# Graph attention: logits issued a slot ahead, heads' operands by two transfers, softmax totals from the exponentials

**Trace summary.** One profiled execution on the slowest core, in us unless ns is written; L12 is line 12 of the kernel. 1 busy time (PEld: TensorE's weight loads), 2 busy tenths in 40 slices (PEclk: granted clock), 3 DMA queues, 4 the chain that ended last, 5 costly groups with the idle time before them and its releaser, 6 DMA issues. The chain is left out here.

```text
span 1665.4 us, 40034 instructions
## 1 busy us (share of the span) xinstructions
PE 1374.2 (83%) x9480; PEld 1186.3 (71%) x9481; DVE 1120.6 (67%) x4532; ACT 971.5 (58%) x2389; POOL 560.3 (34%) x877
## 2 busy tenths in 40 slices
PE   2999979998478888888888888878888499999950
PEld 1777779998257766767676777767777489999950
DVE  3999856665478888888888888866655444444425
ACT  1666646664277777777777777744444244444433
POOL 3887621111211111111111100017767545555540
PEclk9999989999589999999999999979998899999985
DMA  7322110000100000000000000033111322222239
GB/s 215 101 89 88 63 30 1 0 0 1 43 15 15 15 15 16 14 15 14 15 14 15 14 15 15 2 127 70 44 41 40 67 64 70 71 70 71 70 85 252
DMA packets 94616, 82.57 MB, mean 50 GB/s; under 512 B 11062, under 2 KB 79030, under 8 KB 94390
## 3 DMA queue, kind: packets, MB, share of 16 engines
q1 hardware_dynamic: 75302, 57.71, 12.4%
q0 software_dynamic: 8704, 17.91, 3.4%
q10 hardware_dynamic: 10512, 5.90, 1.4%
HBM read 56.50 MB, written 24.20 MB: 48 GB/s over the span
## 5 line engine op out<-in xcount | busy, mean ns | idle before, releaser
L880 PE MATMUL c_po<-c_V,c_ET 128*128 128x129 f32 x2048 | 279.9, 280 | 86.0 <-DVE c_z L685 83.6
L880 PEld LDWEIGHTS c_po<-c_V,c_ET 128*128 128x128 f32 x2048 | 249.4, 191 | 109.2 <-DVE c_z L685 67.7
L787 ACT ACTIVATE c_E<-c_L,c_shift 128x256 f32<-128x256 f32 x512 | 234.1, 511 | 1.4 <-DVE c_shift L740 1.4
L774 ACT COPY c_ET<-c_pe 128x512 f32<-128x512 f32 x256 | 149.3, 584 | 145.0 <-PE c_pe L103 143.7
L1514 ACT ACTIVATE e_hT<-e_ph,e_b 128x256 f32<-128x256 f32 x288 | 120.8, 471 | 170.1 <-PE e_ph L1544 168.6
L652 DVE CUSTOM_DVE_ANT_0 c_L<-c_pk,c_mask 128x256 f32<-128x256 f32 x512 | 208.5, 410 | 13.7 <-PE c_pk L838 13.7
L659 DVE SCALAR_TENSOR_TENSOR c_L<-c_L 128x512 f32<-128x512 f32 x256 | 175.3, 685 | 7.7 <-PE c_pk L838 3.3
L749 POOL TENSOR_TENSOR c_ve<-c_mv,lneps 128x2 f32<-128x2 f32 x32 | 16.3, 510 | 475.7 <-DVE c_mv L731 475.7
L1496 POOL DMA_INDIRECT rows_out<-e_y,e_to x144 | 140.4, 975 | 57.2 <-issue 57.2
L685 DVE SCALAR_TENSOR_TENSOR c_z<-c_po,c_inv,c_z 128x128 f32<-128x128 f32 x448 | 155.3, 347 | 2.2
L103 PEld LDWEIGHTS c_pe<-ident,c_E 128*128 128x128 f32 x1024 | 123.7, 142 | 45.8 <-issue 41.0
(11 more groups left out here) (220 smaller groups left out, 2626.0 us busy)
## 6 DMA issues: line engine op xcount, KB each, us to landing
e_xg<-rows_in SPq DMA_DIRECT2D x72, 129.0 KB
a_AT<-in_adjT SPq DMA_DIRECT2D x32, 256.0 KB, 2.7
WC<-in_WrT SPq DMA_DIRECT2D x32, 256.0 KB, 2.8
c_AN<-in_adj SPq DMA_DIRECT2D x32, 256.0 KB, 2.7
f_y<-rows_out SPq DMA_DIRECT2D x16, 512.0 KB, 6.1
X<-in_x SPq DMA_DIRECT2D x8, 512.0 KB, 7.3
c_head_keys<-c_qkT SPq DMA_DIRECT2D x256, 1.5 KB
out<-X ACTq DMA_DIRECT2D x8, 512.0 KB, 4.4
```

The costliest lines, as they stand in the source:

```text
L774: act.copy(ET[w % 2][:, :], p_e[w % 2][:, :]).then_inc(e_sb, 1)
L787: act.activation(E[par(g)][:, t, h, :], L[par(g)][:, t, h, :], ACT.Exp, bias=shift[par(g)][:, n:n + 1]).then_inc(exped, 1)
L880: mm = nc.tensor.matmul(p_o[i % 2][:, c:c + D + 1], ET[w % 2][:, (2 * k + m) * P:(2 * k + m + 1) * P], V[par(g)][:, m, n % HEADS, :], star ...
```

**Timings so far.**

- median of three executions: 1666.63 us (1666.51 to 1670.59)
- the profiled execution's own time: 1667.06 us
- span of the trace: 1665.4 us
- busy share TensorE, VectorE, ScalarE, GpSimd: 83%, 67%, 58%, 34%
- graph attention, from the first statistics to the last weighing: about 423 to 1105 us
- granted TensorE clock, mean: 0.946

**Reference program.**

```python
def _L1_gnn_ref(feats, adj_mat, fc_w, fc_b, q_w, q_b, k_w, k_b, fp_w, fp_b):   # HEADS = 8, dim = 128
    feat_proj = (feats @ fc_w + fc_b).reshape(bs, n, HEADS, dim).transpose(0, 2, 1, 3)
    q = feat_proj @ q_w + q_b
    k = feat_proj @ k_w + k_b
    logits = q + jnp.swapaxes(k, -1, -2)
    masked = logits + (1.0 - adj_mat[:, None]) * NEG
    masked = jax.nn.leaky_relu(masked, negative_slope=0.01)
    attn = jax.nn.softmax(masked, axis=-1)
    out = attn @ feat_proj
    out = out.transpose(0, 2, 1, 3).reshape(bs, n, HEADS * dim)
    out = out @ fp_w + fp_b + feats
    return jax.nn.sigmoid(out)
...
x = x + _L1_gnn_ref(_layernorm(x, axis=-1), adj, ...)
```

**Modification.** Three things, in one edit. First, the logits of head w+1 are issued in subslot w, ahead of the transposes, and those of head 0 of the next graph in subslot 7; VectorE weighs ahead of the maxima of a subslot, and the splitting of queries and keys moves one subslot earlier. Second, the queries' operand gets a copy per head, and each operand of a graph is filled by one transfer which reads the 24 rows with a broadcast over the heads, in place of eight and three transfers; the rows of queries and keys lie packed together for it, and ScalarE fills the constant part of the wider operand once. Third, each exponential accumulates its row sum into `total`, one reciprocal per graph inverts all 16, and the column of ones in `V` with its column in the products is gone.

```diff
+def query_row(b, k):
+    return (2 * b * PARTS + k) * HEADS
+def key_row(b, k):
+    return ((2 * b + 1) * PARTS + k) * HEADS
...
-        queriesT = two("c_queriesT", [P, NODES], BF16)
+        queriesT = two("c_queriesT", [P, HEADS, NODES], BF16)
-        V = two("c_V", [P, TILES, HEADS, D + 1])
+        V = two("c_V", [P, TILES, HEADS, D])
+        total = two("c_total", [P, TILES * HEADS])
-        HEAD_MOVES = HEADS + PARTS
+        HEAD_MOVES = 2
@@ sync
-                        own = 2 * HEADS * par(g)
-                        for h in range(HEADS):
-                            sp.dma_start(head_keys[par(g)][h:h + 65:32, h, :], qkT[own + h:own + h + 65:32, :]).then_inc(headed[par(g)], 16)
-                        for k in range(PARTS):
-                            row = 32 * k + HEADS
-                            sp.dma_start(queriesT[par(g)][row:row + HEADS, :], qkT[own + row:own + row + HEADS, :]).then_inc(headed[par(g)], 16)
+                        for to, first in ((queriesT, query_row(par(g), 0)), (head_keys, key_row(par(g), 0))):
+                            own = slice(first, first + PARTS * HEADS)
+                            sp.dma_start(to[par(g)][own, :, :], qkT[own, :].unsqueeze(1).to_broadcast([PARTS * HEADS, HEADS, NODES])).then_inc(headed[par(g)], 16)
@@ vector
-                    def invert(g, i):
+                    def invert(g):
                         if g:
-                            first, end = GROUPS[i]
-                            dve.wait_ge(attended, count(g, 8, (end + 1) // 2))
-                            if i == 0:
-                                dve.wait_ge(weighted, count(g, 16, back=2))
-                            totals = p_o[i % 2][:, 0:(end - first) * (D + 1)].rearrange("p (h d) -> p h d", d=D + 1)[:, :, D]
-                            dve.reciprocal(inv[par(g)][:, first:end], totals).then_inc(inverse, 1)
+                            dve.wait_ge(exped, count(g, 16))
+                            dve.wait_ge(weighted, count(g, 16, back=2))
+                            dve.reciprocal(inv[par(g)][:, :], total[par(g)][:, :]).then_inc(inverse, 1)
                     def weigh(g, n):
-                                dve.wait_ge(inverse, count(g, 6, i + 1))
+                                dve.wait_ge(inverse, count(g, 1))
+                                dve.wait_ge(attended, count(g, 8, (GROUPS[i][1] + 1) // 2))
...
-                        invert(g, i)
+                        if w == 2:
+                            invert(g7)
                         if not g and w:
                             leak(w - 1)
+                        weigh(g, n)
                         maxima(w, 0)
-                        weigh(g, n)
-                        if g and w:
-                            leak(w - 1)
...
                         weigh(g, n + 1)
+                        maxima(w, 1)
...
+                        if g and w:
+                            leak(w - 1)
+                        if n + 2 < end:
+                            weigh(g, n + 2)
...
-                        maxima(w, 1)
...
-                        if n + 2 < end:
-                            weigh(g, n + 2)
@@ scalar
+                                act.wait_ge(inverse, count(g, 1, back=2))
...
-                                act.activation(E[par(g)][:, t, h, :], L[par(g)][:, t, h, :], ACT.Exp, bias=shift[par(g)][:, n:n + 1]).then_inc(exped, 1)
+                                act.activation(E[par(g)][:, t, h, :], L[par(g)][:, t, h, :], ACT.Exp, bias=shift[par(g)][:, n:n + 1],
+                                               accum_out=total[par(g)][:, n:n + 1]).then_inc(exped, 1)
@@ tensor
-                    def logits(h):
-                        if g := g5:
+                    def logits(g, h):
+                        if g:
...
-                                mm = nc.tensor.matmul(p_k[h % 2][:, t * NODES:(t + 1) * NODES], queriesT[par(g)][:, t * P:(t + 1) * P],
+                                mm = nc.tensor.matmul(p_k[h % 2][:, t * NODES:(t + 1) * NODES], queriesT[par(g)][:, h, t * P:(t + 1) * P],
                                                       head_keys[par(g)][:, h, :], start=True, stop=True)
...
-                                    mm = nc.tensor.matmul(p_o[i % 2][:, c:c + D + 1], ET[w % 2][:, (2 * k + m) * P:(2 * k + m + 1) * P],
+                                    mm = nc.tensor.matmul(p_o[i % 2][:, c:c + D], ET[w % 2][:, (2 * k + m) * P:(2 * k + m + 1) * P],
                                                           V[par(g)][:, m, n % HEADS, :], start=(m == 0), stop=(m == 1))
                     for w in range(8):
+                        logits(*((g5, w + 1) if w < 7 else (g4, 0)))
                         turn(w)
-                        logits(w)
...
                         if w:
                             attend(w - 1)
                         if w % 2 == 0:
                             value_rows(w // 2)
@@ gnn1_weights, scalar
+            def _(act):
+                act.wait_ge(picks, PICKS)
+                for b in range(2):
+                    act.copy(queriesT[b][:, :, :], pick_key[b][:, :].unsqueeze(2).to_broadcast([P, HEADS, NODES]))
```

More of the change, by code:

```diff
@@ L1 @@
+import itertools
 from contextlib import ExitStack
@@ L559, in gnn1 @@
         part2 = sb("c_part2", [P, 1])
-        queriesT = two("c_queriesT", [P, NODES], BF16)
+        queriesT = two("c_queriesT", [P, HEADS, NODES], BF16)
         head_keys = two("c_head_keys", [P, HEADS, NODES], BF16)
-        V = two("c_V", [P, TILES, HEADS, D + 1])
-        gnn1_weights(nc, outer, values_w, qk_w, qk_c, out_c, minus, part1, part2, queriesT, head_keys, V, raw, raw_in)
+        V = two("c_V", [P, TILES, HEADS, D])
+        gnn1_weights(nc, outer, values_w, qk_w, qk_c, out_c, minus, part1, part2, queriesT, head_keys, raw, raw_in)
         AN = two("c_AN", [P, TILES, NODES])
@@ L674, in weigh @@
                             t, i = n // HEADS, group_of(n)
-                            c = (n - GROUPS[i][0]) * (D + 1)
+                            c = (n - GROUPS[i][0]) * D
                             if n == GROUPS[i][0]:
-                                dve.wait_ge(inverse, count(g, 6, i + 1))
+                                dve.wait_ge(inverse, count(g, 1))
+                                dve.wait_ge(attended, count(g, 8, (GROUPS[i][1] + 1) // 2))
                             if n % HEADS == 0:
@@ L708, in body @@
                         weigh(g, n + 1)
+                        maxima(w, 1)
+                        if w == 5 and (h := g0):
+                            for t in range(TILES):
+                                dve.bn_aggr(mv[par(h)][:, t, :], st[par(h)][:, t, :]).then_inc(stats, 1)
+                        if g and w:
+                            leak(w - 1)
+                        if n + 2 < end:
+                            weigh(g, n + 2)
                         if w == 2:
@@ L713, in body @@
                                     dve.bn_stats(st[par(h)][:, t, :], x[:, t * D:(t + 1) * D]).then_inc(stats, 1)
[L714 to L718, removed]
+                        if w == 2 and (h := g3) and par(h):
+                            dve.wait_ge(split, pairs(h, 5, 2))
+                            dve.scalar_tensor_tensor(out=rest[:, :], in0=part[:, :], scalar=part1[:, 0:1], in1=rest[:, :],
+                                                     op0=ALU.mult, op1=ALU.add).then_inc(split, 1)
+                        if w == 3 and (h := g3) and par(h):
                             dve.wait_ge(split, pairs(h, 5, 4))
@@ L727, in body @@
                             dve.scalar_tensor_tensor(out=x, in0=th[par(h)][:, :], scalar=0.5, in1=x, op0=ALU.mult, op1=ALU.add).then_inc(added, 1)
-                        maxima(w, 1)
-                        if w == 5 and (h := g0):
-                            for t in range(TILES):
-                                dve.bn_aggr(mv[par(h)][:, t, :], st[par(h)][:, t, :]).then_inc(stats, 1)
-                        if n + 2 < end:
-                            weigh(g, n + 2)
                     if g := g5:
@@ L784, in body @@
                                 act.wait_ge(e_turned, count(g, 8, back=2))
+                                act.wait_ge(inverse, count(g, 1, back=2))
                             for n in (2 * w, 2 * w + 1):
                                 t, h = n // HEADS, n % HEADS
-                                act.activation(E[par(g)][:, t, h, :], L[par(g)][:, t, h, :], ACT.Exp, bias=shift[par(g)][:, n:n + 1]).then_inc(exped, 1)
+                                act.activation(E[par(g)][:, t, h, :], L[par(g)][:, t, h, :], ACT.Exp, bias=shift[par(g)][:, n:n + 1],
+                                               accum_out=total[par(g)][:, n:n + 1]).then_inc(exped, 1)
                         if (g := at(3)) and par(g):
-                            if w == 1:
+                            if w == 0:
                                 act.wait_ge(qk, pairs(g, 1))
@@ L792, in body @@
```

(64 more changed lines are left out.)

**Estimate beforehand.** No engine alone bounded the 20.0 us slot; engines waiting for each other filled the time above TensorE's 17.1. From 1667 us, minus 30 (slots), minus 8 (fill), plus 2 (setup) gave 1631 us, range 1608 to 1654.

**After the run.** New time over old: 0.945, so faster.

The changed kernel takes 1575.7 us (median; 1573.5 to 1576.7) against 1666.6 us: a ratio of 0.945, with a 95% interval of 0.9434 to 0.9465.

What follows compares the result with a forecast made beforehand.

Steps and rivals of the forecast that it cites:

- the main term: Attention stage, steady slots: 1.2 us gained per slot, over 25 full slots 30 us.
- I put the slot at 18.8, a gain of 1.2: Attention stage, one graph's slot: from 20.0 to 18.8 us, as two engines at 17.1 us won't fit without gaps.
- where the waits were: Attention stage: TensorE waits 2.8 us per graph for the weighing, VectorE 2.4 us for logits just issued.
- fill and setup: Attention's start: two transfers save about half the first logits' waits (10.6 and 5.9 us), 8 us; wider operand setup costs 2.
- the price of the accumulation on ScalarE: Attention exponentials: 16 accumulator reads per graph at 0.09 us each, 1.4 us per graph, bringing ScalarE to 17.1 us.
- the rival: Attention slots: logits ahead of transposes need newer maxima, late VectorE blocks TensorE; slot 20.4 us, time 1674 us; slower: chance 0.07.

**Why the forecast of 1631 us was too careful.**

The direction and the waits that the forecast went by were right; the size of the main term was not, and the part that the transfers play in the steady slots was not in the sum. Ratios below are to the kernel before, and microseconds are the ratio's distance from 1 (or from another ratio) times 1666.6 us; by ratio the gain is 92 us, by the medians 91. The ratios' 95% intervals reach 3 to 8 us to either side.

| kernel | ratio | slot, us |
|---|---|---|
| before | 1 | 20.2 |
| transfers alone changed | 0.9893 | 20.2 |
| order alone changed | 0.9839 | 19.9 |
| transfers and totals changed, order old | 1.0043 | 21.1 |
| the same, with four buffers for the totals | 0.9963 | 20.7 |
| order and totals changed, transfers old | 0.9798 | 19.3 |
| order and transfers changed, totals old | 0.9544 | 18.4 |
| all three | 0.945 | 17.8 |

**The main cause** is the new order on top of the two transfers. With both and the totals left as before the kernel is 76 us faster, where the order alone gives 27 us and the transfers alone 18 us: 31 us come only when they are together (some 12 us to either side, an estimate from the three intervals). Put the old order back into the changed kernel (with four buffers for the totals, so that the exponentials don't wait for them) and 85 us of the 92 are gone. That is more than the order is worth with the totals left as before, 58 us (0.9893 less 0.9544): 16 us are what the totals bring in the new order, and the old order with the new totals is 12 us slower than with the old ones (0.9963 against 0.9893). The order removes a circle: VectorE waited for logits that TensorE had issued just then, so its weighing came late, so TensorE's products waited for it. Before, TensorE waited 22.6 us in 160 for the weighing, and 83.6 us in the whole run; after, 1.3 us in the whole run. The order is what took it away: with the order alone changed this wait was 3.2 us in 320, with the transfers alone changed 44.6 us.

**The step that failed: "I put the slot at 18.8, a gain of 1.2", times 25 slots.** The forecast held that TensorE and ScalarE, both at 17.1 us of work, could not fit in a slot without gaps, and left 1.7 us for them. The slot came to 17.8 us, with TensorE busy for 96% of it (153.7 of 160 us) and ScalarE for 94% (150.5). So two PSUM banks each were enough to even out the bursts between the engines almost entirely. The count was short too: 29 slots from the first graph's tanh to the 30th got shorter, not 25. They gave 70 us where 30 stood in the sum.

**Right: where the waits were.** 2.8 and 2.4 us per graph of TensorE and VectorE waiting for each other were read off the waits, and 2.4 us per slot came back with all three parts of the change. The forecast took half of that, for a wait of TensorE that went away as a whole.

**Missed: that two parts of the change depend on each other.** The transfers were put down to the fill alone. With the logits of the next graph issued in the last subslot, the operand has less time to land: in the changed kernel with the eleven transfers put back, TensorE waited 21.1 us in 320 for the queries' transfer, 2.6 us in every second slot, and the slot grew from 17.8 to 19.3 us. In the kernel before, the same lateness was not seen in the steady slots, since there the logits stood a subslot later; transfers alone left the slot at 20.2 us. With the order alone changed the wait was there too, 18.2 us in 320; over 29 slots of 19.9 us that makes an estimated 33 us, about the 31 us that come only with both. So the 58 us that come with the transfers in the changed kernel are only about 18 us of fill and weights phase, and for the rest a wait that the new order would have brought in. In that kernel with the eleven transfers TensorE's clock also fell once in four graphs (0.65 and 0.50 over 4 us, where the changed kernel shows 1.00), and what that costs was not separated from the wait.

**Mis-sized: fill and setup, 6 us forecast, 17.9 us measured** (the start of the first graph's tanh). The wait of the first logits was halved as forecast, 10.6 to 5.0 us, and the second, 5.9 us, went entirely; with 4.9 us of setup that makes 16.4 of the 17.9. The clock is no separate gain here: TensorE stood at its lower level (0.50) up to 460 us before and up to 448 us after, some 15 us past the first logits in both. The setup was to cost 2 us and saved 4.9: the stage's first normalised features were added to the residual's constant at 421.7 us where that was 426.6 us. In the kernel before, two small copies of VectorE in the weights phase lasted as long as a cast on GpSimd beside them:

```profile
412.30 1.89 POOL L955 CAST c_head_keys<-w_pick_query 128x2048 bf16<-128x2048 f32 x1
...
412.35 1.93 DVE L966 COPY w_key_cols<-w_fc_b 128x8 f32<-128x8 f32 x1
...
414.18 1.89 POOL L955 CAST c_head_keys<-w_pick_query 128x2048 bf16<-128x2048 f32 x1
...
414.24 1.85 DVE L966 COPY w_key_cols<-w_fc_b 128x8 f32<-128x8 f32 x1
```

```profile
412.67 0.15 DVE L991 COPY w_key_cols<-w_fc_b 128x8 f32<-128x8 f32 x1
...
413.81 3.73 POOL L974 CAST c_head_keys<-w_pick_query 128x2048 bf16<-128x2048 f32 x2
...
415.11 0.16 DVE L1004 COPY c_qk_w<-w_pqk 128x8 f32<-128x8 f32 x1
```

After the change (second fence) the longer preparation on GpSimd starts its casts at 413.8 us, behind the last of these copies, and each copy takes 0.15 to 0.20 us; the two stretched ones are 3.5 of the 4.9 us. The copies that do fall beside the casts now read PSUM (the last row) and are not stretched. In the kernel with the eleven transfers and the old preparation put back, two copies took 1.84 and 1.83 us again. The added work on GpSimd thus went with a shorter phase. That it is the overlap which stretched the copies rests on these rows; it was not tried by itself. The Trainium skill, SBUF — State Buffer, section "SBUF: two separate sides", says that VectorE and GpSimd share a pair of ports as an exclusive lock held for a whole instruction, which on VectorE's side concerns its two-port modes (the skill counts an fp32 copy within SBUF among them) and some instructions with two SBUF inputs. The copies of 1.93 and 1.85 us within SBUF beside casts of 1.89 us agree with it, and so do the copies out of PSUM of 0.15 and 0.16 us.

**Nearly right: the price of the accumulation on ScalarE.** 0.09 us per exponential was taken from a square of the first stage, and the exponentials of the changed kernel start 0.50 us apart where two took 0.92 us and one 0.51 us before, 0.41 us apart. ScalarE's load came to 16.7 us per slot (150.5 of 160 us, times 17.8), not 17.1: against the same kernel without the accumulation its busy time rose by 37.6 us (972.0 to 1009.6), 1.2 us per graph where 1.4 were forecast. The totals as a whole gave 16 us in the changed order, in which VectorE has 23 us less work in the whole run (1118.7 to 1095.7 us) and TensorE no longer waits for the weighing (7.0 us in 320 without the change of the totals); how much of the gain each of the two holds was not tried. With the old order, transfers and totals together (with six small reciprocals kept) were 12 us slower than transfers alone, 0.9963 against 0.9893 (their intervals meet at 0.9941): taking work from VectorE bought nothing there.

**Why the rival did not come.** It held that logits ahead of the transposes would make TensorE wait for newer maxima and push the slot to 20.4 us. That wait is there, 10.4 us in 320, or 0.6 us per graph: about a ninth of the 5.2 us of waits it replaces.

**What stays open.** TensorE's new order and VectorE's new order were not tried one without the other. Behind the attention the same code took 3.4 us less in the changed kernel's trace, and no row says why. That the slots of the old order with the new totals are longer than before (20.7 against 20.2 us) lies in one slot of four, at the turn of the loop over four graphs: 23.6 to 25.3 us there, with TensorE at 0.50 to 0.66 of its clock for some 4 us after an idle stretch of 3.5 us. Why that stretch is longer in this kernel was not tried. The totals were not tried alone. In the changed kernel more than half of what TensorE still stands idle falls in the same slot of four: 1.7 us of 19.9, against 1.2 us in the other three together (52.2 us, of which it was busy for 51.0).

**What to carry to other kernels.**

When two engines wait for each other in a circle, ask which operation can go a stage ahead, and ask what supports taking only half of the wait as the gain: here the slot came down to the busiest engine's work plus 4% (17.8 us for 17.1 us of work). Moving work ahead shortens the time its inputs have to arrive: check the transfers' time from issue to landing against the new place, for a change of the transfers that shows only in the fill by itself (18 us) carried another 31 us with the new order. And when a part of a change is undone for a test, look for waits that the undoing itself brings in, as a buffer that is now read later.

**What the runs showed of the hardware.**

- Eleven small transfers took 7.6 us to issue on the queue for 24 KB, 0.7 us each, and two broadcasts 1.6 us for 192 KB: the number of transfers set how late the last one started, not the bytes.
- A copy of 128x8 elements within SBUF on VectorE took 1.93 us beside a cast on GpSimd, and 0.15 us without one; the same size out of PSUM took 0.16 us beside such a cast.
- After an idle stretch of 3.5 us at the turn of the loop TensorE ran at its lower clock (0.50) in the 2 us from 646 us, with a mean of 0.66 in the 2 us before (old order, four buffers for the totals); a group of eight products took 1.99 us there, against 1.06 to 1.16 us at full clock.
- Once in four graphs VectorE's first instruction of a slot came about 3 us late (below, in the kernel with the old order), under the name of exponentials, though the last that it needed had ended at 636.4 us; a turn of the loop holds four graphs. Even in the changed kernel one slot in four took 19.7 to 19.9 us in the steady stretch, and the others 17.1 to 17.8 us.

```profile
641.00 0.18 DVE L676 RECIPROCAL c_inv<-c_total 128x3 f32<-128x3 f32 x1 [3.42 <-ACT c_E L796]
...
644.52 1.99 PE L891 MATMUL c_po<-c_V,c_ET 128*128 128x128 f32 x8 [3.46 <-DVE c_z L693]
```

The Trainium skill, Runtime: NRT & Kernel Launch, section "Instruction fetch mechanics", says that a taken branch whose target is outside the fetched pages forces a fetch before execution can go on. The late first instruction once per turn fits that, and the changed kernel's trace has DMA packets of instructions crowded there: eight in the 16 us from 608 to 624 us, around the late start at 619.2 us, and five in the 63 us behind. That VectorE waited for one of them no run shows.
